# State-space stage: fewer GpSimd products in every fourth channel, rows of B ahead of xproj, bank P read in the last step

## The chip, the cores and the metric

The kernel runs as one program on one core of a Trainium2 chip. The metric is the device time in microseconds (us) of one execution, as the median of several runs. A profile of one execution gives the rows below.

## The reference, cut to what matters

The input x is (4, 512, 64, 64), float32. Layer 0 is a state-space block. After a group norm, the 64*64 positions are a sequence of L = 4096, and the 512 features are layer-normed and cut into four groups of 128; each group of each sample runs through the same small state-space model:

```python
xz = x @ in_proj.T ; xi, z = split(xz)          # 128 -> 2 x 256
xc = silu(causal_conv4(xi) + conv_b)
dbc = xc @ x_proj.T                             # dt (8), B (16), C (16)
dt = softplus(dt @ dt_proj.T + dt_b)
h[d,s] = exp(dt*A[d,s]) * h[d,s] + dt*xc * B[s] # over the sequence
y[d]   = sum_s h[d,s] * C[s] + xc*D
out = (y * silu(z)) @ out_proj.T + skip * x
```

The four groups are put together again, layer-normed, projected (512 to 512) and added to x. Layer 1 is an attention of linear cost and a quantised dense layer. The change is in layer 0 only.

## The kernel before, in words

The function mamba_stage holds layer 0. The work is cut into tiles of T = 512 positions. A body of the loop (there are 16) handles one tile of two samples, and in each tile the four feature groups ("channels") in turn: 8 channels in a body, 128 in all. Here channel 0, 1, 2 and 3 stand for the four groups, and a block is four channels; there are 32 blocks.

A channel has 16 steps, one for each state s. The 256 inner features stand as two halves m, and partitions hold two states beside one another, so that one step handles two scans of 128x512. In step s:

- ScalarE makes dA = exp(dt*A) for each half (L704) into one PSUM tile, as soon as the scan before has read it.
- VectorE makes the product u*B for step s+1 (L796, tile dbx; drive), then scans step s (L814, tile h). B comes from a PSUM bank bB, into which TensorE spreads a row pair (L554, spread). Bank kk serves states 2kk and 2kk+1.
- For the states of POOL_STEPS (3, 6, 8 and 15) GpSimd makes the product instead (L946, tile dbp, one buffer), in steps 0, 4, 6 and 13, from rows of B that SyncE loads (tile bq, b_load). The second, third and fourth wait until the scan of the one before has read dbp, the first for the last scan of the channel before.
- GpSimd multiplies h with C (L956, tile hc, weigh), up to HR = 4 steps behind.
- TensorE sums hc into yp (L564, total). GpSimd's weigh(4) needs the buffer that total(0) has read, and so on.

Each engine works off its own instructions in the order in which body writes them. Within a channel the next channel is prepared: TensorE convolves into banks P and Q in step 0 (conv), ScalarE makes xc in step 3, TensorE multiplies xc by x_proj (L468, xproj), adds the skip term (L559, skip_term, which needs VectorE's yg of step 3, L826), and totals states 0 and 1, all in its step 3. GpSimd makes lost, dt and u (L926, L932, L937) in steps 8 and 10, SyncE copies dt and then u into the layout of the scans (dt_twice, u_twice, four transfers each), and VectorE's product for state 0 of the next channel (in step 15) waits for u's. Row spreads kk = 2 and 3 stand in TensorE's steps 2 and 4, after the xproj of step 3 for the second.

Beside this the LayerNorms and the projection run in the steps called extra: in channel 0 VectorE subtracts the mean from bank P (centre, L785, 128x2048) and from bank Q, in channels 2 and 3 it adds a projected group to the residual from bank P and one from bank Q (post, L845). Bank P's are in its step 14 (EP_DVE), after that step's scans and so ahead of the product for state 0 of the next channel; bank Q's in step 15. In channel 2 GpSimd has the two scalings of LayerNorm as well (scaled, L898, 128x2048, steps 1 and 4).

Of the kernel before, what the change touches and what calls it, by code (L numbers as in the profile page):

```python
# [22 lines left out]
NPAIR = NS // 2  # L23
CPAIRS = 2
CPARTS = NPAIR // CPAIRS
CSTEPS = 2 * CPAIRS
POOL_STEPS = (3, 6, 8, 15)
POOL_AT = (0, 4, 6, 13)
LN = 2


def need(eng, sem, value):

    if isinstance(value, int) and value <= 0:
        return
    eng.wait_ge(sem, value)
# [190 lines left out]
def mamba_stage(nc, io, k, x1, cd):  # L227
# [12 lines left out]
    with ExitStack() as ctx:  # L240
        def sb(name, shape, dt=F32):
            return ctx.enter_context(nc.sbuf_tensor(name, shape, dt))
# [14 lines left out]
        dbc = [sb(f"dbc{j}", [P, T]) for j in range(2)]  # L257
# [4 lines left out]
        dbp = sb("dbp", [P, NM, T])  # L262
        h = [sb(f"h{j}", [P, NM, T]) for j in range(HR)]
        cq = [sb(f"cq{j}", [P, CPAIRS, T]) for j in range(2)]
        bq = sb("bq", [P, len(POOL_STEPS), T])
        hc = [sb(f"hc{j}", [P, NM, T]) for j in range(HR)]
        yg = sb("yg", [P, NM, T])
        ex, lost = u, yg
# [54 lines left out]
        def q_no(what, i, rel):  # L323
# [1 line left out]


        CONV_PE, XPROJ_PE, D_PE, OUT_PE, DT_PE, Z_PE, EP_PE, EQ_PE = 0, 3, 3, 4, 6, 11, 13, 14
        SPREAD_PE = {2: 2, 4: 3, 5: 4, 7: 5, 9: 6, 11: 7, 13: 8, 15: 9}
        XC_ACT, DBC_ACT, EXP_ACT, ONE_ACT, LN_ACT, Z_ACT = 3, 5, 8, 9, 10, 12
        SCALE1_ACT, SQ1_ACT, SQ2_ACT, RS1_ACT, RS2_ACT = (10, 10, 11, 11), 1, 2, 15, 0  # L330
        AFFINE1_ACT, AFFINE2_ACT = (4, 4, 6, 6), (8, 10, 10, 11)
        YG_DVE, OUT_DVE, REL_DVE, EP_DVE, EQ_DVE = 3, 6, 10, 14, 15
        LOST_POOL, DT_POOL, U_POOL, ROWS_POOL = 8, 10, 10, 11
        SCALED1_POOL, SCALED2_POOL, HALO_IN_POOL, HALO_OUT_POOL = 1, 4, 7, 12
        TOTAL = [[], [(1, NS - 2), (1, NS - 1)], [], [(0, 0), (0, 1)], [], [(0, 2), (0, 3)]] + [
            [(0, t - 2)] for t in range(6, NS)]
        ND = NS - len(POOL_STEPS)

        def by_dve(s):
            return sum(t not in POOL_STEPS for t in range(s))  # L340

        block = ctx.enter_context(nc.Block())

# [21 lines left out]
        def _(sp):  # L365
# [33 lines left out]
            def b_load(g, q):  # L399

                need(sp, dbp_ready, len(POOL_STEPS) * g)
                for a, s in enumerate(POOL_STEPS):
                    spread_rows(bq[:, a:a + 1, :], q, s // 2, 1, b_ld)

            def twice(to, src, done):
# [13 lines left out]
            def body(i, first, last):  # L419
                for ch in range(CH):  # L420
                    g, j, q = CH * i + ch, ch // KT, ch % 2
                    after = not (last and ch == CH - 1)
                    if not (first and ch == 0):
                        c_load(g, q, 1)
                    if ch % KT == 0 and not first:
                        store(i - 1, j, i, ch - 1)
                        if j:
                            load_xr(i, 0)
                        else:
                            load_xr(i - 1, 1)  # L430
                    c_load(g, q, 2)
                    if ch % KT == 0 and has_ln1(last, ch):
                        if not (first and ch == 0):
                            sp.wait_ge(Q_free, q_no("out", i, ch - 1) + 1)
                        load_xn(i + j, 1 - j)
                    if after:
                        rows_out(g + 1, i, ch + 1, 1 - q)
                    c_load(g, q, 3)
                    if after:
                        dt_twice(g + 1, 1 - q)  # L440
                        u_twice(g + 1, 1 - q)
                        c_load(g + 1, 1 - q, 0)
                        b_load(g + 1, 1 - q)

            load_xn(0, 0)
            sp.dma_start(xr[:, :, :], block_of(x, 0, 0)).then_inc(xr_ld, 16)
# [1 line left out]
            sp.wait_ge(c_out, 16)  # L448
            c_load(0, 0, 0)
            c_load(0, 0, 1)  # L450
            b_load(0, 0)
            dt_twice(0, 0)
            u_twice(0, 0)
            bodies(sp, body)
# [7 lines left out]
        def _(pe):  # L462
# [86 lines left out]
            def spread(g, kk, q):  # L549


                s = 2 * kk - 3
                need(pe, dbx_ready, ND * g + by_dve(s + 1) if kk > 1 else ND * (g - 1) + by_dve(s + NS + 1))
                mm(bB[kk % 2][:, :], k["sel"][:, kk, :], dbc[q][:, :], start=True, stop=True).then_inc(B_ready, 1)  # L554

            def skip_term(g, q):
                need(pe, yg_ready, g)
# [10 lines left out]
            def body(i, first, last):  # L568
                for ch, s, before, after in steps(first, last):
                    g = CH * i + ch  # L570
                    if after and s == CONV_PE:
                        for m in range(NM):
                            conv(i, ch + 1, m)
                    if after and s == XPROJ_PE:
                        xproj(i, ch + 1)
                    if s == D_PE:
                        skip_term(g, ch % 2)
                    for back, t in TOTAL[s]:
                        if before or not back:
# [25 lines left out]
            xproj(0, 0)  # L605
            step_size(0, 0)
            for kk in range(2):
                spread(0, kk, 0)
            gate(0, 0)
            bodies(pe, body)  # L610
            for s in range(2):
# [167 lines left out]
        def _(dve):  # L779
# [8 lines left out]
            def drive(n, s, ch, g):  # L788

                if s == 0:  # L790
                    dve.wait_ge(u_ld, 64 * (g + 1))
                if s % 2 == 0 or s - 1 in POOL_STEPS:
                    dve.wait_ge(B_ready, NPAIR * g + s // 2 + 1)
                need(dve, scan_done, NM * (n - 1))
                b = (ND * ch + by_dve(s)) % 2
                tt(dbx[b][:, :, :], u2[ch % 2][:, s % 2, :, :], bB[s // 2 % 2][:, :].unsqueeze(1).broadcast_to([P, NM, T]),  # L796
                   ALU.mult).then_inc(dbx_ready, 1)

            def scans(n, s, ch, g, at):

                if s in POOL_STEPS:
                    a = POOL_STEPS.index(s)
                    dve.wait_ge(dbp_ready, len(POOL_STEPS) * g + a + 1)
                    src = dbp
                else:
                    dve.wait_ge(dbx_ready, ND * g + by_dve(s) + 1)
                    src = dbx[(ND * ch + by_dve(s)) % 2]
# [53 lines left out]
            def body(i, first, last):  # L861
                for ch, s, before, after in steps(first, last):
                    g = CH * i + ch
                    n = NS * g + s
                    if s < NS - 1:
                        if s + 1 not in POOL_STEPS:
                            drive(n + 1, s + 1, ch, g)
                    elif after:
                        drive(n + 1, 0, ch + 1, g + 1)
                    scans(n, s, ch, g, i % PAIRS * CH + ch)  # L870
# [7 lines left out]

            centre(Q_ready, Q_free, 0, bQ, xn[0])
            positive(0)  # L880
            drive(0, 0, 0, 0)
            bodies(dve, body)
            LAST = BODIES - 1
            gated(NG - 1, LAST, CH - 1, NG)
# [8 lines left out]
        def _(pool):  # L893
# [45 lines left out]
            def drive(g, q, a):  # L939
                s = POOL_STEPS[a]  # L940
                if a == 0:
                    pool.wait_ge(b_ld, 32 * len(POOL_STEPS) * (g + 1))
                    pool.wait_ge(u_ld, 64 * (g + 1))

                need(pool, scan_done, NM * (NS * (g if a else g - 1) + POOL_STEPS[a - 1] + 1))
                tt(dbp[:, :, :], u2[q][:, s % 2, :, :],  # L946
                   bq[:, a, :].unsqueeze(1).broadcast_to([P, NM, T]), ALU.mult).then_inc(dbp_ready, 1)

            def weigh(n, g, s):
# [9 lines left out]
            def body(i, first, last):  # L959
                for ch, s, before, after in steps(first, last):  # L960
# [1052 lines left out]
```

## Time and profile before

| | us |
|---|---|
| median of 3 runs | 11400.96 (11392.08 to 11407.11) |
| profiled execution | 11409.0 |
| its span | 11407.3 |
| VectorE busy | 9541.7 (84%) |
| TensorE busy | 9321.1 (82%) |
| GpSimd busy | 8037.8 (70%) |
| ScalarE busy | 6683.6 (59%) |

A span is from the first instruction to the last. Busy time is that of instructions that compute; waits are not in it. The state-space stage takes up to some 8305 us of the span, and layer 1 the rest. PE is TensorE's matmul, DVE VectorE, ACT ScalarE, POOL GpSimd.

### The profile page before, as it was taken

Reading aid. Unit: us, or ns where it says so; the run is one execution under the profiler, and the core shown is the slowest. Engines: PE = TensorE matmul, PEld = TensorE weight load, DVE = VectorE, ACT = ScalarE, POOL = GpSimd, SP = SyncE. Lnnn points to the kernel's source line nnn. Section 1 sums busy time; section 2 is a strip of 40 time slices with the busy share of each in tenths; the row PEclk is TensorE's granted clock in tenths of the full one; section 3 lists DMA queues with packets and bytes.
Section 4 is the critical chain, followed back from the end, with each engine's and each line's share of the span. In section 5 each row is a group of like instructions: output and inputs, shape, how many; then the busy total and the mean of one; then the engine's idle time right before and its main releaser. Section 6 shows DMA issues by size and latency. Waiting matters only on the chain. (4 is left out here: it accounts for less than half of the span.)

```text
span 11407.3 us, 125234 instructions
## 1 busy us (share of the span) xinstructions
PE 9321.1 (82%) x28836; PEld 3801.1 (33%) x28836; DVE 9541.7 (84%) x9102; ACT 6683.6 (59%) x10154; POOL 8037.8 (70%) x4118
## 2 busy tenths in 40 slices
PE   3887888888888888888888888888769888888887
PEld 1222222222222222222222222222235555555554
DVE  5998898998989999999889998998947777777776
ACT  3677676766766767677767676777623333333332
POOL 2888888888888889888888888888822233332322
PEclk8899999999999999999999999999989999999998
DMA  5333334333434344333333443333310000000000
GB/s 168 91 94 93 98 95 102 97 99 90 101 89 101 94 106 101 94 96 95 96 96 97 103 103 92 96 95 97 90 51 27 24 24 24 24 24 25 26 24 20
DMA packets 525406, 902.30 MB, mean 79 GB/s; under 512 B 65400, under 2 KB 203808, under 8 KB 522400
## 3 DMA queue, kind: packets, MB, share of 16 engines
q1 hardware_dynamic: 524576, 893.08, 30.5%
q8 instruction: 296, 4.85, 0.2%
q14 instruction: 534, 4.37, 0.1%
HBM read 545.76 MB, written 75.50 MB: 54 GB/s over the span
## 5 line engine op out<-in xcount | busy, mean ns | idle before, releaser
L956 POOL TENSOR_TENSOR hc<-h,cq 128x1024 f32<-128x1024 f32 x2048 | 4801.9, 2361 | 789.9 <-DVE h L814 627.6
L704 ACT ACTIVATE dA<-dt,A 128x512 f32<-128x512 f32 x4096 | 2781.8, 687 | 2339.2 <-DVE h L814 2302.8
L814 DVE TENSOR_TENSOR_SCAN h<-dA,state,dbx 128x512 f32<-128x512 f32 x3072 | 3732.3, 1266 | 277.4 <-ACT dA L704 274.4
L564 PE MATMUL yp<-hc,both 128*64 128x512 f32 x8192 | 2254.9, 646 | 964.3 <-POOL hc L956 963.5
L796 DVE TENSOR_TENSOR dbx<-u,bB 128x1024 f32<-128x1024 f32 x1536 | 1872.0, 1219 | 359.9 <-PE bB L554 219.1
L1916 POOL TENSOR_TENSOR a_half<-a_l 128x256 f32<-128x256 f32 x256 | 193.5, 756 | 1728.5 <-DVE a_l L1777 1728.5
L814 DVE TENSOR_TENSOR_SCAN h<-dA,state,dbp 128x512 f32<-128x512 f32 x1024 | 1255.6, 1268 | 91.4 <-POOL dbp L946 91.4
L946 POOL TENSOR_TENSOR dbp<-u,bq 128x1024 f32<-128x1024 f32 x512 | 1207.3, 2358 | 154.6 <-DVE h L814 95.7
L564 PEld LDWEIGHTS yp<-hc,both 128*64 128x64 f32 x8192 | 452.2, 139 | 2542.9 <-POOL hc L956 1649.2
L554 PE MATMUL bB<-dbc,sel 128*128 128x512 f32 x2048 | 1293.1, 717 | 3.3 <-DVE dbx L796 3.3
L468 PE MATMUL bP<-xc,w_xp 128*128 128x512 f32 x512 | 368.5, 859 | 486.1 <-ACT xc L660 486.1
L554 PEld LDWEIGHTS bB<-dbc,sel 128*128 128x128 f32 x2048 | 334.5, 205 | 926.1 <-issue 738.3
L1280 PE MATMUL a_pr<-a_up,a_wo 128*128 128x512 f32 x1024 | 507.8, 642 | 4.9 <-POOL a_up L1918 4.9
L1702 DVE TENSOR_TENSOR a_prd<-a_q,a_k 128x512 f32<-128x512 f32 x512 | 498.9, 1034 | 7.9 <-PE a_bg L1344 7.9
L704 ACT ACT_TABLE_LOAD x382 | 490.1, 1283 | 6.7
L1906 POOL TENSOR_TENSOR a_X<-a_X,a_qn 128x512 f32<-128x512 f32 x128 | 215.7, 1713 | 391.4 <-DVE a_qn L1678 391.4
L468 PE MATMUL bP<-xn,w_tap 128*128 128x512 f32 x1024 | 468.1, 600 | 15.5 <-ACT xn L648 9.9
L1777 DVE TENSOR_TENSOR a_l<-a_wb,a_v 128x512 f32<-128x512 f32 x512 | 329.2, 684 | 177.2 <-PE a_wb L1384 144.9
L468 PE MATMUL bQ<-xn,w_tap 128*128 128x512 f32 x1024 | 460.5, 592 | 1.0 <-ACT sq L642 1.0
L710 ACT ACTIVATE state<-h 128x2 f32 (+1 forms) x2047 | 389.0, 190 | 0.0
L559 PE MATMUL yp<-xc,ddiag 128*128 128x512 f32 x512 | 328.3, 777 | 35.6 <-DVE yg L826 35.0
L468 PEld LDWEIGHTS bP<-xc,w_xp 128*128 128x128 f32 x512 | 113.3, 245 | 679.1 <-ACT xc L659 512.5
(244 smaller groups left out, 14533.8 us busy)
## 6 DMA issues: line engine op xcount, KB each, us to landing
cq<-cd SPq DMA_DIRECT2D x1024, 256.0 KB, 4.0
bq<-cd SPq DMA_DIRECT2D x1024, 128.0 KB, 4.2
dt<-dt SPq DMA_DIRECT2D x512, 256.0 KB, 4.4
u<-u SPq DMA_DIRECT2D x512, 256.0 KB, 4.8
xs<-in_x_dram SPq DMA_DIRECT2D x16, 2048.0 KB, 7.7
xn<-in_x_dram SPq DMA_DIRECT2D x32, 1024.0 KB, 5.4
xr<-in_x_dram SPq DMA_DIRECT2D x32, 1024.0 KB, 5.3
x<-xr SPq DMA_DIRECT2D x32, 1024.0 KB, 5.7
```

The costliest lines, as they stand in the source:

```text
L468: ins = mm(bank[:, :], w, v, start=(a == 0), stop=(a == last))
L554: mm(bB[kk % 2][:, :], k["sel"][:, kk, :], dbc[q][:, :], start=True, stop=True).then_inc(B_ready, 1)
L564: ins = mm(yp[m * HALF:(m + 1) * HALF, s % 2, :], k["both"][:, :], hc[s % HR][:, m, :], start=False, stop=(s >= NS - 2))
L704: A(dA[:, m, :], dt2[q][:, s % 2, m, :], ACT.Exp, scale=k["A"][:, s % 2 * NM + m, s // 2:s // 2 + 1]).then_inc(dA_ready, 1)
L710: A(kept[:, s % 2, :, s // 2:s // 2 + 1], h[s % HR][:, :, T - 1:T], ACT.Copy).then_inc(st_saved, 1)
L796: tt(dbx[b][:, :, :], u2[ch % 2][:, s % 2, :, :], bB[s // 2 % 2][:, :].unsqueeze(1).broadcast_to([P, NM, T]), ALU.mult).then_inc(dbx_ready, 1)
L814: nc.vector.tensor_tensor_scan(h[s % HR][:, m, :], dA[:, m, :], src[:, m, :], start, ALU.mult, ALU.add).then_inc(scan_done, 1)
L946: tt(dbp[:, :, :], u2[q][:, s % 2, :, :], bq[:, a, :].unsqueeze(1).broadcast_to([P, NM, T]), ALU.mult).then_inc(dbp_ready, 1)
L956: tt(hc[s % HR][:, :, :], h[s % HR][:, :, :], cq[part % 2][:, kk % CPAIRS, :].unsqueeze(1).broadcast_to([P, NM, T]), ALU.mult).then_inc(hc ...
L1280: ins = mm(bank, wt, mv, start=(a == 0), stop=(a == last))
L1702: ins = tt(prd[:, x % 2, a, :].rearrange("p (s t) -> p s t", s=NB), q[:, c, n * W:(n + 1) * W].unsqueeze(1).broadcast_to([P, NB, W]), kx[: ...
L1777: tt(l2[:, n % 2, :], wb[n % 2][:, :], v[:, c, :], ALU.mult).then_inc(wb_free, 1)
```

## The change

GpSimd's states are listed for each of the four channels. In channel 2 states 3 and 6 go to VectorE, so GpSimd makes two products (states 8 and 15, in steps 6 and 13). Counters of products are computed by two functions. TensorE's spread for kk = 2 moves from step 2 to step 1, that for kk = 3 from step 4 to step 3, and spreads of the same channel stand ahead of xproj, skip term and totals within a step. VectorE's bank P read moves from step 14 to step 15, so behind the product for state 0 of the next channel and the last scans.

```diff
-POOL_STEPS = (3, 6, 8, 15)
-POOL_AT = (0, 4, 6, 13)
+POOL_STEPS = ((3, 6, 8, 15), (3, 6, 8, 15), (8, 15), (3, 6, 8, 15))
+POOL_AT = ((0, 4, 6, 13), (0, 4, 6, 13), (6, 13), (0, 4, 6, 13))
...
-        bq = sb("bq", [P, len(POOL_STEPS), T])
+        bq = sb("bq", [P, max(len(a) for a in POOL_STEPS), T])
...
-        SPREAD_PE = {2: 2, 4: 3, 5: 4, 7: 5, 9: 6, 11: 7, 13: 8, 15: 9}
+        SPREAD_PE = {1: 2, 3: 3, 5: 4, 7: 5, 9: 6, 11: 7, 13: 8, 15: 9}
...
-        YG_DVE, OUT_DVE, REL_DVE, EP_DVE, EQ_DVE = 3, 6, 10, 14, 15
+        YG_DVE, OUT_DVE, REL_DVE, EP_DVE, EQ_DVE = 3, 6, 10, 15, 15
...
+        def by_pool(i, rel, s=0):
+            blocks, c = divmod(rel, KT)
+            return 2 * BLOCK_POOL * i + (BLOCK_POOL * blocks + sum(len(a) for a in POOL_STEPS[:c])
+                                         + sum(t < s for t in POOL_STEPS[c]))
+
+        def by_dve(i, rel, s=0):
+            blocks, c = divmod(rel, KT)
+            return 2 * BLOCK_DVE * i + (BLOCK_DVE * blocks + sum(NS - len(a) for a in POOL_STEPS[:c])
+                                        + sum(t not in POOL_STEPS[c] for t in range(s)))
...
-                need(sp, dbp_ready, len(POOL_STEPS) * g)
-                for a, s in enumerate(POOL_STEPS):
+                need(sp, dbp_ready, by_pool(i, rel))
+                for a, s in enumerate(POOL_STEPS[rel % KT]):
                     spread_rows(bq[:, a:a + 1, :], q, s // 2, 1, b_ld)
...
                             conv(i, ch + 1, m)
+                    kk = SPREAD_PE.get(s, -1)
+                    if 0 <= kk < NPAIR:
+                        spread(i, ch, kk)
                     if after and s == XPROJ_PE:
                         xproj(i, ch + 1)
...
-                    kk = SPREAD_PE.get(s, -1)
-                    if 0 <= kk < NPAIR:
-                        spread(g, kk, ch % 2)
-                    elif kk >= NPAIR and after:
+                    if kk >= NPAIR and after:
...
-                if s % 2 == 0 or s - 1 in POOL_STEPS:
+                if s % 2 == 0 or s - 1 in POOL_STEPS[rel % KT]:
                     dve.wait_ge(B_ready, NPAIR * g + s // 2 + 1)
...
-                    for a in range(len(POOL_STEPS)):
-                        if s == POOL_AT[a]:
-                            drive(g, ch % 2, a)
+                    for a, at in enumerate(POOL_AT[c]):
+                        if s == at:
+                            drive(g, i, ch, a)
```

## Rows read from the trace of the kernel before

**Rows 1.** Windows view, 29 whole blocks: busy time of each engine, clock, DMA.
```profile
712.90:8061.70 7348.80, 6020.56 (x15312) 1944.70 (x15312) 6647.52 (x5743) 5119.89 (x8180) 6472.29 (x2784) 0.92 0.39 97
```
**Rows 2.** Groups by line, VectorE, same stretch: busy, mean ns, idle before, releasers.
```profile
L796 DVE TENSOR_TENSOR dbx<-u,bB 128x1024 f32<-128x1024 f32 x1392 | 1696.5, 1219 | 311.4 <-PE bB L554 198.3 <-DMA u<-u 57.3 <-issue 25.3
L814 DVE TENSOR_TENSOR_SCAN h<-dA,state,dbp 128x512 f32<-128x512 f32 x929 | 1139.2, 1268 | 86.7 <-POOL dbp L946 86.7
...
L785 DVE TENSOR_TENSOR xn<-xn,bP 128x2048 f32<-128x2048 f32 x29 | 65.9, 2274 | 17.7 <-PE bP L468 17.7
...
L845 DVE SCALAR_TENSOR_TENSOR xr<-bP,pb,xr 128x512 f32<-128x512 f32 x58 | 43.0, 741 | 25.0 <-PE bP L468 23.0
```
**Rows 3.** Groups by line, GpSimd, same stretch.
```profile
L956 POOL TENSOR_TENSOR hc<-h,cq 128x1024 f32<-128x1024 f32 x1856 | 4351.8, 2361 | 718.4 <-DVE h L814 571.4 <-PE yp L564 146.6
```
**Rows 4.** Timeline, VectorE, channels 1, 2, 3, 0: start, length, idle before.
```profile
4088.86 1.22 DVE L796 TENSOR_TENSOR dbx<-u,bB 128x1024 f32<-128x1024 f32 x1 [2.84 <-PE bB L554]
...
4150.34 1.22 DVE L796 TENSOR_TENSOR dbx<-u,bB 128x1024 f32<-128x1024 f32 x1 [1.20 <-PE bB L554]
...
4189.22 1.22 DVE L796 TENSOR_TENSOR dbx<-u,bB 128x1024 f32<-128x1024 f32 x1 [0.66 <-DMA u<-u]
...
4204.30 1.22 DVE L796 TENSOR_TENSOR dbx<-u,bB 128x1024 f32<-128x1024 f32 x1 [1.39 <-PE bB L554]
...
4277.93 1.22 DVE L796 TENSOR_TENSOR dbx<-u,bB 128x1024 f32<-128x1024 f32 x1 [1.30 <-PE bB L554]
...
4313.34 1.22 DVE L796 TENSOR_TENSOR dbx<-u,bB 128x1024 f32<-128x1024 f32 x1
```
**Rows 5.** Timeline, GpSimd, the same channels.
```profile
4087.05 4.67 POOL L956 TENSOR_TENSOR hc<-h,cq 128x1024 f32<-128x1024 f32 x2 [3.81 <-PE yp L564]
4092.53 2.36 POOL L946 TENSOR_TENSOR dbp<-u,bq 128x1024 f32<-128x1024 f32 x1 [0.81 <-DVE h L814]
...
4147.15 2.38 POOL L946 TENSOR_TENSOR dbp<-u,bq 128x1024 f32<-128x1024 f32 x1
...
4158.60 2.38 POOL L946 TENSOR_TENSOR dbp<-u,bq 128x1024 f32<-128x1024 f32 x1
...
4177.38 2.36 POOL L937 TENSOR_TENSOR u<-dt,xc 128x1024 f32<-128x1024 f32 x1
...
4218.56 2.36 POOL L946 TENSOR_TENSOR dbp<-u,bq 128x1024 f32<-128x1024 f32 x1 [1.26 <-DVE h L814]
...
4276.11 4.67 POOL L956 TENSOR_TENSOR hc<-h,cq 128x1024 f32<-128x1024 f32 x2 [1.70 <-PE yp L564]
4281.60 2.37 POOL L946 TENSOR_TENSOR dbp<-u,bq 128x1024 f32<-128x1024 f32 x1 [0.81 <-DVE h L814]
...
4300.50 2.37 POOL L937 TENSOR_TENSOR u<-dt,xc 128x1024 f32<-128x1024 f32 x1
```
**Rows 6.** Timeline, TensorE, xproj and what follows it, the same channels.
```profile
4079.17 3.75 PE L468 MATMUL bP<-xc,w_xp 128*128 128x512 f32 x4 [5.28 <-ACT xc L660]
4082.72 3.08 PE L559 MATMUL yp<-xc,ddiag 128*128 128x512 f32 x4
...
4141.90 2.53 PE L468 MATMUL bP<-xc,w_xp 128*128 128x512 f32 x4 [3.69 <-ACT xc L660]
4144.22 3.05 PE L559 MATMUL yp<-xc,ddiag 128*128 128x512 f32 x4
4147.20 1.94 PE L564 MATMUL yp<-hc,both 128*64 128x512 f32 x8
...
4206.45 1.95 PE L468 MATMUL bP<-xc,w_xp 128*128 128x512 f32 x4 [2.29 <-ACT xc L660]
...
4269.53 3.62 PE L468 MATMUL bP<-xc,w_xp 128*128 128x512 f32 x4 [4.69 <-ACT xc L660]
```
**Rows 7.** Windows view, channel 1's and channel 3's xproj; the clock is the third-last number.
```profile
4079.10:4082.90 3.80, 3.73 (x5) 1.69 (x6) 3.32 (x4) 3.07 (x5) 3.80 (x2) 0.50 0.19 57
...
4206.40:4211.00 4.60, 3.89 (x10) 1.38 (x10) 4.60 (x5) 2.68 (x4) 3.03 (x2) 1.00 0.00 0
```

More of the change, by code:

```diff
@@ L336, in mamba_stage @@
             [(0, t - 2)] for t in range(6, NS)]
-        ND = NS - len(POOL_STEPS)
-        def by_dve(s):
-            return sum(t not in POOL_STEPS for t in range(s))
+        BLOCK_POOL = sum(len(a) for a in POOL_STEPS)
+        BLOCK_DVE = KT * NS - BLOCK_POOL
+        def by_pool(i, rel, s=0):
[6 more added lines that the diff above has]
+                                        + sum(t not in POOL_STEPS[c] for t in range(s)))
         block = ctx.enter_context(nc.Block())
@@ L397, in c_load, with b_load @@
                 spread_rows(cq[part % 2], q, NS + part * CPAIRS, CPAIRS, c_ld[part % 2])
-            def b_load(g, q):
-                need(sp, dbp_ready, len(POOL_STEPS) * g)
-                for a, s in enumerate(POOL_STEPS):
+            def b_load(i, rel, q):
+                need(sp, dbp_ready, by_pool(i, rel))
+                for a, s in enumerate(POOL_STEPS[rel % KT]):
                     spread_rows(bq[:, a:a + 1, :], q, s // 2, 1, b_ld)
@@ L442, in body @@
                         c_load(g + 1, 1 - q, 0)
-                        b_load(g + 1, 1 - q)
+                        b_load(i, ch + 1, 1 - q)
             load_xn(0, 0)
@@ L450, in _ @@
             c_load(0, 0, 1)
-            b_load(0, 0)
+            b_load(0, 0, 0)
             dt_twice(0, 0)
@@ L547, in extra_Q, with spread @@
                 in_Q(q_no("e", i, ch), pairs)
-            def spread(g, kk, q):
+            def spread(i, rel, kk):
                 s = 2 * kk - 3
-                need(pe, dbx_ready, ND * g + by_dve(s + 1) if kk > 1 else ND * (g - 1) + by_dve(s + NS + 1))
-                mm(bB[kk % 2][:, :], k["sel"][:, kk, :], dbc[q][:, :], start=True, stop=True).then_inc(B_ready, 1)
+                need(pe, dbx_ready, by_dve(i, rel, s + 1) if kk > 1 else by_dve(i, rel - 1, s + NS + 1) if rel or not isinstance(i, int) or i else 0)
+                mm(bB[kk % 2][:, :], k["sel"][:, kk, :], dbc[rel % 2][:, :], start=True, stop=True).then_inc(B_ready, 1)
             def skip_term(g, q):
@@ L580, in body @@
                             total(g - back, t)
-                    kk = SPREAD_PE.get(s, -1)
-                    if 0 <= kk < NPAIR:
-                        spread(g, kk, ch % 2)
-                    elif kk >= NPAIR and after:
+                    if kk >= NPAIR and after:
                         if kk == NPAIR:
                             pe.wait_ge(P_free, p_no("xproj", i, ch + 1) + 1)
-                        spread(g + 1, kk - NPAIR, 1 - ch % 2)
+                        spread(i, ch + 1, kk - NPAIR)
                     if before and s == OUT_PE:
@@ L607, in _ @@
             for kk in range(2):
-                spread(0, kk, 0)
+                spread(0, 0, kk)
             gate(0, 0)
@@ L786, in centre, with drive, scans @@
                     .then_inc(free, 1)
-            def drive(n, s, ch, g):
+            def drive(n, s, i, rel, g):
                 if s == 0:
                     dve.wait_ge(u_ld, 64 * (g + 1))
-                if s % 2 == 0 or s - 1 in POOL_STEPS:
+                if s % 2 == 0 or s - 1 in POOL_STEPS[rel % KT]:
                     dve.wait_ge(B_ready, NPAIR * g + s // 2 + 1)
                 need(dve, scan_done, NM * (n - 1))
-                b = (ND * ch + by_dve(s)) % 2
-                tt(dbx[b][:, :, :], u2[ch % 2][:, s % 2, :, :], bB[s // 2 % 2][:, :].unsqueeze(1).broadcast_to([P, NM, T]),
+                b = by_dve(0, rel, s) % 2
+                tt(dbx[b][:, :, :], u2[rel % 2][:, s % 2, :, :], bB[s // 2 % 2][:, :].unsqueeze(1).broadcast_to([P, NM, T]),
                    ALU.mult).then_inc(dbx_ready, 1)
[L799 to L803, printed above, removed]
+            def scans(n, s, i, ch, at):
+                if s in POOL_STEPS[ch % KT]:
+                    dve.wait_ge(dbp_ready, by_pool(i, ch, s + 1))
                     src = dbp
                 else:
-                    dve.wait_ge(dbx_ready, ND * g + by_dve(s) + 1)
-                    src = dbx[(ND * ch + by_dve(s)) % 2]
+                    dve.wait_ge(dbx_ready, by_dve(i, ch, s + 1))
+                    src = dbx[by_dve(0, ch, s) % 2]
                 need(dve, st_saved, n - HR + 1)
@@ L865, in body @@
                     if s < NS - 1:
-                        if s + 1 not in POOL_STEPS:
-                            drive(n + 1, s + 1, ch, g)
+                        if s + 1 not in POOL_STEPS[ch % KT]:
+                            drive(n + 1, s + 1, i, ch, g)
                     elif after:
-                        drive(n + 1, 0, ch + 1, g + 1)
-                    scans(n, s, ch, g, i % PAIRS * CH + ch)
+                        drive(n + 1, 0, i, ch + 1, g + 1)
+                    scans(n, s, i, ch, i % PAIRS * CH + ch)
                     if before and s == YG_DVE:
@@ L880, in _ @@
             positive(0)
-            drive(0, 0, 0, 0)
+            drive(0, 0, 0, 0, 0)
             bodies(dve, body)
@@ L937, in step_input, with drive @@
                 tt(u[:, :, :], dt[:, :, :], xc[q][:, :, :], ALU.mult).then_inc(u_ready, 1)
-            def drive(g, q, a):
-                s = POOL_STEPS[a]
+            def drive(g, i, rel, a):
+                s = POOL_STEPS[rel % KT][a]
                 if a == 0:
-                    pool.wait_ge(b_ld, 32 * len(POOL_STEPS) * (g + 1))
+                    pool.wait_ge(b_ld, 32 * by_pool(i, rel, NS))
                     pool.wait_ge(u_ld, 64 * (g + 1))
-                need(pool, scan_done, NM * (NS * (g if a else g - 1) + POOL_STEPS[a - 1] + 1))
-                tt(dbp[:, :, :], u2[q][:, s % 2, :, :],
+                need(pool, scan_done, NM * (NS * g + POOL_STEPS[rel % KT][a - 1] + 1 if a else
+                                            NS * (g - 1) + POOL_STEPS[(rel - 1) % KT][-1] + 1))
+                tt(dbp[:, :, :], u2[rel % 2][:, s % 2, :, :],
                    bq[:, a, :].unsqueeze(1).broadcast_to([P, NM, T]), ALU.mult).then_inc(dbp_ready, 1)
```

## The prediction

> **What bounds the kernel now.** I read the windows view first, over 29 whole blocks of the state-space stage [rows 1]: a block takes 7348.8 / 29 = 253.4 us, VectorE is busy for 6647.5 us of the stretch (90%) and GpSimd for 6472.3 (88%). Two engines so near each other hold one another up, so a busy share alone decides nothing. The groups by line say what VectorE waits for [rows 2]: 198.3 us for the spread rows of B, which is 6.8 us per block; 86.7 us for GpSimd's products (3.0 per block); 57.3 us for the transfers of u; and 17.7 and 23.0 us for bank P (0.6 and 0.8). Then I walked through one block, channels 1, 2, 3 and 0, in the timelines. VectorE waits for B 2.84 us in channel 1, 1.20 in channel 2, 1.39 in channel 3 and 1.30 in channel 0, together 6.73, so this block is a typical one [rows 4].
>
> GpSimd's timeline shows what is harder to see [rows 5]. It idles in the first half of a channel, but from its third product (state 8, step 6) it has no idle worth naming until u is done. From u's end to VectorE's next product lie 4189.22 - (4177.38 + 2.36) = 9.5 us in channel 2 [rows 4, 5], the transfers. So the start of GpSimd's product for state 8 sets u, u sets the transfers, and they set the next channel: VectorE's product for state 0 ends its wait on them. I call that start the anchor. A gain on VectorE before the anchor counts only as far as the anchor comes earlier. Two things hold the anchor: the scan of state 6 (VectorE), and GpSimd's own queue ahead of it, in which weigh(4) waits for TensorE's total(0) (3.81 us of idle in channel 1, 1.70 in channel 0). Over the whole stretch these waits are 146.6 us [rows 3], 5.1 per block.
>
> **Spreads earlier.** Spread kk = 2 no longer stands behind the totals of states 14 and 15, kk = 3 no longer behind xproj, skip term and totals. Both have their rows of B early enough: what kk = 3 waits for is the product for state 2 (state 3 in channel 2), made in VectorE's steps 1 and 2, while TensorE sits idle before xproj for 5.28, 3.69, 2.29 and 4.69 us in the four channels [rows 6]. So the spread (about 1.0 us, an estimate: two matmul passes over 512 columns, half of xproj's four in 1.95) goes into idle time. No instruction is added on TensorE. I take all 6.73 us of waits for B as gone. What is late next is the anchor, by channel:
>
> - Channel 1: the scan of state 6 could be 2.84 us earlier. GpSimd idles only 0.81 before the anchor [rows 5], so if weigh(4) stays where it is, 0.81 is the gain; if weigh(4) moves too, 2.84. I take 1.6.
> - Channel 3: the wait (1.39) is early, at the product for state 4, and weigh(3), which waits for that scan, moves with it. The anchor waits for VectorE there (1.26 idle). Gain 1.39.
> - Channel 0: GpSimd idles 0.81 before the anchor, and the wait removed is 1.30; weigh(4) waited on TensorE. Between 0.81 and 1.30, I take 1.1.
>
> Between the ends stands weigh(4), and so how long xproj and skip term take on TensorE. The clock decides that. After 5.28 us of idle xproj takes 3.75 us and the granted clock in it is 0.50, that is 1.2 GHz; after 2.29 us it takes 1.95 us at 1.00, that is 2.4 GHz [rows 6, 7]. The idle stretches become 1.0 to 1.1 us shorter, and are then about 4.2, 2.6, 1.2 and 3.6 us. I take about half of what the fast clock would give.
>
> The Trainium skill ("TensorE: Matmul & The Clock Gate", section "What's actually happening") says that the gate opens and closes with how busy TensorE has lately been and knows only two speeds; the trace agrees, with 0.50 and 1.00. By that rule the spread inside the gap speaks for more of the fast clock, and the sum would lie at the upper ends above, which is the first rival's time.
>
> **Two products off GpSimd in channel 2.** They are 2 x 2.36 us of GpSimd [rows 5] against 2 x 1.22 of VectorE, some 1.13 each on its path, since instructions overlap by 0.1 [rows 2, 4]. The product for state 3 is made in GpSimd's step 0, before a wait for VectorE's scans, so its absence is idle time. The product for state 6 (4147.15) lies in the stretch without idle: the anchor (4158.60) could start 2.36 earlier. But weigh(4) would then be due at 4147.15, and total(0) ends near 4147.20 + 1.1 = 4148.3, with weigh(4) at 4148.5: 1.35 of the 2.36 is lost, gain 1.0. Skip term needs yg, which VectorE makes after step 3's scans and so 1.13 later for the added product: its current start at 4144.22 [rows 6] just holds. If skip term took the 1.9 us of a fast clock, the full 2.36 would nearly come. I take 1.6. VectorE's own path in channel 2 loses 1.13 x 2, but gains the 3.0 us wait for the product of state 8 and 1.2 for B [rows 2, 4], so it has slack; the transfers end last there. Without the slack the cost would be 2.3 us a block, 72 us. SyncE issues four row transfers fewer for channel 2, behind u's and so on nobody's path: nothing.
>
> **Bank P in the last step.** Before, centre or post stood between the scans of state 14 and the product for state 0, partly inside the wait for u. The wait for u is 0.66 us after post in channel 2 [rows 4]. Now post comes after the last scans, and the wait for u grows by its length; so it costs its 0.74 us in channels 2 and 3, twice [rows 2]: 1.5. In channel 0 centre takes 2.27. There u's transfers land by the 9.5 us at 4300.50 + 2.37 + 9.5 = 4312.4, and the product starts at 4313.34 [rows 4, 5]: 0.95 comes back, cost 1.3. Against this the wait for bank P in channel 0, 0.6 per block, is gone [rows 2]; post's (0.8 per block) was mostly cover for the transfers and I count nothing. The move lets the scans of state 15 and GpSimd's last weigh go earlier, without effect on the next anchor. TensorE's convolution for the next channel needs bank P free; it also needs bank Q, which was read in step 15 before, and its result is used in step 3. I cost that at nothing; if it delayed xc it would cost up to 2.2 us in channel 1. Total for the move: 2.8 - 0.6 = 2.2 us a block, bounds 0 (u's transfers not binding, then only order changes) and 3.8 (the whole lengths, nothing returned).
>
> **Sum.** Anchors: 1.6 + 1.6 + 1.4 + 1.1 = 5.7 us per block. Less 2.2: 3.5. Times 32 blocks: 112 us. From the profiled execution's 11409.0 that gives 11297; it lies 8 us above the median of the runs, so 11289, which I round to 11290. With the lower ends (0.81 + 1.0 + 1.39 + 0.81 = 4.0, less 2.2) it is 1.8 per block, 58 us, 11343. Layer 1 isn't touched.
>
> **Rivals.**
> The anchor comes fully forward. TensorE's clock stays at 2.4 GHz through xproj and skip term in every channel, weigh(4) never holds GpSimd, and anchors gain 2.84 + 2.36 + 1.39 + 1.30 = 7.9 us; less 2.2 is 5.7, times 32 is 182 us: 11219. For it: the fast clock after 2.29 us of idle in channel 3. Against: 4.2 us of idle remain in channel 1, close to the 4.69 after which xproj still took 3.62 in channel 0 [rows 6].
>
> The waits only change their name. TensorE is no faster, yg in channel 2 comes late (the added product ahead of it) and takes that channel's gain, and the anchors gain 0.8, 0, 1.4 and 0.8 = 3.0; the move costs 2.8 because bank P's wait had been cover as well. 0.2 per block, 6 us: 11395, no change. For it: the skip term's start in channel 2 leaves yg no slack.
>
> Slower: reading bank P late. If u's transfers, not the rows of B, decide every channel and anchors don't move, the move's price stands alone: 0.74 + 0.74 + 1.3 = 2.8 us less what bank P's wait gives (0.6) is 2.2 a block, +70 us: 11471. It decides as soon as anchors gain under 2.2 us per block. For it: the wait for u is there already, 57.3 us over the stretch [rows 2], with post as its cover. Against: GpSimd's idle of 0.81, 1.26 and 0.81 before the anchor is VectorE's doing and can go.
>
> That the change does not do what it says: a spread that isn't earlier because its wait for a product holds TensorE's queue. It would show as idle TensorE before bB, and xproj late; with 2.29 us or more of idle before xproj in every channel [rows 6] I give it no chance of its own and leave it within the slower case.
>
> **How the numbers follow.** Forecast 0.60 (11290, from 11235 to 11370), full gain 0.15, names change 0.13, slower 0.12. A difference of 0.2% (23 us) is about what measurement can tell from none. Faster by more: 0.60 + 0.15 + 0.05 of the third = 0.80; within: 0.08; slower: 0.12. The range goes from 11205 to 11380: about a tenth is left out on top and some at the bottom.
>
> **What would show it.** In the profile after: VectorE's waits for B near zero (from 6.8 per block); waits for GpSimd's product small in channel 2; instead waits for u's transfers before the product for state 0, larger than 2.0 per block, and waits for dA in step 13 kept. The anchor, counted from the first scan of its channel, 1.1 to 1.6 us earlier. xproj after 4 us of idle in channel 1 still slow would show the lower end. A block of 249.9 us is the forecast; 253 or more proves it wrong. It is wrong in its reasons if VectorE's idle time goes down by the waits for B alone and no wait for u appears.

## The result, and the profile after

The changed kernel takes 11317.86 us (median of 4 runs, 11314.92 to 11334.56) against 11402.12 before (4 runs): ratio 0.9931 [0.9916, 0.9947], 84 us or 0.7% faster. Forecast was 11290, range 11205 to 11380. The profiled execution took 11334.56 us. So the time lies in the range; whether the reasons hold is another matter, and the trace splits it. The first line is the windows view of the changed kernel over 29 blocks, which answers to [rows 1], then come groups by line of VectorE in the same stretch, which answer to [rows 2] (busy, mean ns, then idle before and its releasers), and GpSimd's weigh, which answers to [rows 3]:

```profile
713.20:8017.70 7304.50, 5954.18 (x15312) 1955.36 (x15312) 6720.91 (x5801) 5119.31 (x8179) 6336.56 (x2727) 0.92 0.38 96
```

```profile
L824 DVE TENSOR_TENSOR_SCAN h<-dA,state,dbx 128x512 f32<-128x512 f32 x2900 | 3527.0, 1266 | 149.6 <-ACT dA L715 149.1 <-POOL hc L967 0.5
L807 DVE TENSOR_TENSOR dbx<-u,bB 128x1024 f32<-128x1024 f32 x1450 | 1767.8, 1219 | 342.2 <-DMA u<-u 268.8 <-issue 36.3
L824 DVE TENSOR_TENSOR_SCAN h<-dA,state,dbp 128x512 f32<-128x512 f32 x813 | 997.0, 1268 | 27.2 <-POOL dbp L957 25.4
...
L796 DVE TENSOR_TENSOR xn<-xn,bP 128x2048 f32<-128x2048 f32 x29 | 65.5, 2259 | 0.0
L855 DVE SCALAR_TENSOR_TENSOR xr<-bQ,pb,xr 128x512 f32<-128x512 f32 x58 | 43.5, 751 | 60.0 <-PE bQ L479 59.8
L855 DVE SCALAR_TENSOR_TENSOR xr<-bP,pb,xr 128x512 f32<-128x512 f32 x58 | 42.1, 725 | 0.0
```

```profile
L967 POOL TENSOR_TENSOR hc<-h,cq 128x1024 f32<-128x1024 f32 x1857 | 4350.5, 2359 | 859.7 <-DVE h L824 710.6 <-PE yp L575 145.9
```

The stretch is 44.3 us shorter (7348.8 to 7304.5; 52.8 in a second execution), not the 101 that 3.5 us per block would make. VectorE's own account closes. It is busy for 73.4 us more, the added products. Its idle time (the length of the stretch less its busy time) falls from 701 to 584 us: the waits for B (198.3) have gone (the view of tile bB has none of VectorE) and bank P's (40.7) are 0, those for GpSimd's products fall by 61, those for dA ahead of the scans with dbx by 106 (from 254.9 to 149.1); but the waits for u go from 57.3 to 268.8, and those for bank Q, 2.7 before, are 59.8 in channels 2 and 3 and 4.6 in channel 0. 73 more work less 118 of idle is the 44.

The other part of the gain lies where nothing was changed. From the last scan to the end of the program it took 3115 us before and takes 3087 now: 28 us, in layer 1.

One channel 3 of the changed kernel shows the chain: GpSimd (the anchor is its product at 6462.81, then u), VectorE at the end of the channel, and TensorE.

```profile
6456.96 4.68 POOL L967 TENSOR_TENSOR hc<-h,cq 128x1024 f32<-128x1024 f32 x2
6462.81 2.35 POOL L957 TENSOR_TENSOR dbp<-u,bq 128x1024 f32<-128x1024 f32 x1 [1.16 <-DVE h L824]
...
6481.69 2.35 POOL L947 TENSOR_TENSOR u<-dt,xc 128x1024 f32<-128x1024 f32 x1
```

```profile
6493.65 1.22 DVE L807 TENSOR_TENSOR dbx<-u,bB 128x1024 f32<-128x1024 f32 x1 [2.04 <-DMA u<-u]
6494.78 2.45 DVE L824 TENSOR_TENSOR_SCAN h<-dA,state,dbp 128x512 f32<-128x512 f32 x2
6497.15 0.73 DVE L855 SCALAR_TENSOR_TENSOR xr<-bP,pb,xr 128x512 f32<-128x512 f32 x1
6499.48 0.75 DVE L855 SCALAR_TENSOR_TENSOR xr<-bQ,pb,xr 128x512 f32<-128x512 f32 x1 [1.60 <-PE bQ L479]
```

```profile
6452.04 1.96 PE L479 MATMUL bP<-xc,w_xp 128*128 128x512 f32 x4 [1.07 <-ACT xc L671]
...
6486.40 1.97 PE L575 MATMUL yp<-hc,both 128*64 128x512 f32 x4 [5.36 <-POOL hc L967]
...
6490.17 4.63 PE L479 MATMUL bP<-y,w_proj 128*128 128x512 f32 x8
6494.73 1.08 PE L575 MATMUL yp<-hc,both 128*64 128x512 f32 x4
6495.74 3.70 PE L479 MATMUL bQ<-y,w_proj 128*128 128x512 f32 x8
```

From u's end (6484.04) to the product for state 0 it is 9.6 us, as before. Then come the last scans and post from bank P, and then VectorE waits for bank Q, whose projection stands on TensorE behind bank P's and ends at 6499.4. TensorE had idled 5.36 us for GpSimd ahead of the totals and the spread that stand before them. In the windows view (the granted clock is the third-last number) the 5.6 us after that gap have 0.50, so 1.2 GHz, and the stretch of bank P's projection 0.78, a mean of both speeds. Bank P's projection takes 4.63 us, bank Q's, with as many matmuls, 3.70:

```profile
6486.40:6492.00 5.60, 5.60 (x9) 1.92 (x10) 4.81 (x4) 3.56 (x8) 5.60 (x3) 0.50 1.03 234
6490.10:6494.90 4.80, 4.80 (x11) 1.94 (x11) 2.76 (x4) 1.52 (x4) 4.80 (x3) 0.78 1.05 227
```

### The profile page after: what moved, and what is told of

It reads as the page before. It is cut to its first block and busy times, and to the rows that moved or that the text cites. A ratio compares the mean times of both kernels' runs of the same rounds, so it can differ in the third digit from the quotient of the medians.

```text
span 11332.8 us, 125232 instructions
## 1 busy us (share of the span) xinstructions
PE 9241.7 (82%) x28836; PEld 3807.0 (34%) x28836; DVE 9622.3 (85%) x9166; ACT 6683.5 (59%) x10154; POOL 7887.5 (70%) x4054
## 5 line engine op out<-in xcount | busy, mean ns | idle before, releaser
L824 DVE TENSOR_TENSOR_SCAN h<-dA,state,dbx 128x512 f32<-128x512 f32 x3200 | 3891.9, 1266 | 160.8 <-ACT dA L715 160.3
L807 DVE TENSOR_TENSOR dbx<-u,bB 128x1024 f32<-128x1024 f32 x1600 | 1950.6, 1219 | 385.5 <-DMA u<-u 303.0
L565 PE MATMUL bB<-dbc,sel 128*128 128x512 f32 x2048 | 1247.1, 694 | 73.8 <-DVE dbx L807 73.7
L957 POOL TENSOR_TENSOR dbp<-u,bq 128x1024 f32<-128x1024 f32 x448 | 1054.5, 2354 | 105.8 <-DVE h L824 55.4
L824 DVE TENSOR_TENSOR_SCAN h<-dA,state,dbp 128x512 f32<-128x512 f32 x896 | 1098.7, 1268 | 28.9 <-POOL dbp L957 27.0
L565 PEld LDWEIGHTS bB<-dbc,sel 128*128 128x128 f32 x2048 | 365.6, 206 | 888.8 <-issue 598.8
L479 PE MATMUL bP<-xc,w_xp 128*128 128x512 f32 x512 | 332.9, 785 | 304.3 <-ACT xc L671 304.3
L936 POOL TENSOR_TENSOR yg<-u,yg 128x1024 f32<-128x1024 f32 x128 | 302.0, 2359 | 34.2 <-ACT yg L696 34.2
```

Source lines behind the costliest of these rows:

```text
L479: ins = mm(bank[:, :], w, v, start=(a == 0), stop=(a == last))
L565: mm(bB[kk % 2][:, :], k["sel"][:, kk, :], dbc[rel % 2][:, :], start=True, stop=True).then_inc(B_ready, 1)
L807: tt(dbx[b][:, :, :], u2[rel % 2][:, s % 2, :, :], bB[s // 2 % 2][:, :].unsqueeze(1).broadcast_to([P, NM, T]), ALU.mult).then_inc(dbx_read ...
L957: tt(dbp[:, :, :], u2[rel % 2][:, s % 2, :, :], bq[:, a, :].unsqueeze(1).broadcast_to([P, NM, T]), ALU.mult).then_inc(dbp_ready, 1)
```

## The experiments

All runs in one table. "29 blocks" is the time from the first scan of the third block to that of the block 29 on; "layer 1" is from the last scan's start to the end. Both are from one profiled execution; in the two of the changed kernel they differ by 8.5 and 3 us. The ratio is of time to the kernel before on the same chip.

| kernel | median us | ratio [95%] | 29 blocks | layer 1 |
|---|---|---|---|---|
| before | 11402 | 1 | 7348.8 | 3115 |
| changed | 11318 | 0.9931 [0.9916, 0.9947] | 7304.5 | 3087 |
| 1 spreads only | 11361 | 0.9965 [0.9953, 0.9977] | 7335.2 | 3082 |
| 2 products only | 11433 | 1.0030 [1.0018, 1.0041] | 7393.3 | 3075 |
| 3 bank P only | 11468 | 1.0058 [1.0044, 1.0072] | 7403.7 | 3116 |
| 4 spreads, products | 11304 | 0.9914 [0.9900, 0.9927] | 7270.6 | 3085 |
| 5 changed, again | 11323 | 0.9933 [0.9919, 0.9947] | 7296.0 | 3084 |
| 6 counters only | 11369 | 0.9971 [0.9961, 0.9982] | 7352.3 | 3084 |
| 7 bank Q in step 13 | 11265 | 0.9884 [0.9869, 0.9900] | 7253.3 | 3070 |
| 8 less behind anchor | 11191 | 0.9816 [0.9801, 0.9831] | 7181.7 | 3080 |
| 9 less ahead of anchor | 11322 | 0.9932 [0.9916, 0.9947] | 7299.4 | 3081 |
| 10 before, eight waits | 11366 | 0.9972 [0.9959, 0.9984] | 7338.5 | 3081 |
| 11 bank Q in 13, P read in 14 | 11265 | 0.9882 [0.9867, 0.9898] | 7234.5 | 3086 |
| 12 as 11, P's group in 12 | 11243 | 0.9862 [0.9847, 0.9877] | 7222.4 | 3083 |

**1 to 4: the parts.** Each undoes parts of the change, 3 makes one line's change in the kernel before:

```diff
 1  POOL_STEPS = ((3, 6, 8, 15),) * 4 ; EP_DVE = 14
 2  SPREAD_PE = {2: 2, 4: 3, ...}, behind xproj and totals ; EP_DVE = 14
 3  before, with EP_DVE = 15
 4  changed, with EP_DVE = 14
```

> Only the spreads of rows of B move; four products and bank P in step 14 stay. Anchor theory (a gain on VectorE counts only as far as GpSimd's product for state 8 starts earlier): the waits for B, 6.8 us per block, go, but the anchors of channels 1, 3 and 0 gain about 1.2 + 1.4 + 1.1 and channel 2's, which GpSimd's own queue holds, nothing: 3.7 us per block, 118 us, about 11283. Rival (VectorE is the bound, each wait removed is time): 6.8 x 32 = 218 us, about 11185.

> Only the two products of channel 2 move to VectorE. Anchor theory: 1.0 to 1.6 us per block from channel 2's anchor, 32 to 51 us, about 11360. Rival (VectorE the bound): 3.0 of wait for GpSimd's product gone, 2.3 of work added, 0.7 per block, 22 us, about 11380.

> Only the read of bank P moves to step 15. Anchor theory: post and centre come to stand behind the wait for u, 2.8 us per block of cost less 0.6 to 1.4 of bank P's own wait: 1.4 to 2.2 per block, 45 to 70 us slower, about 11460. Rival (the wait for bank P is time lost): 1.4 per block gained, about 11357.

> Spreads and products move, bank P is read in step 14 as before. Anchor theory, if the move of bank P costs its 2.2 us per block: 70 us faster than the changed kernel, about 11248. Rival: in the faster kernel VectorE comes to step 14 before TensorE has filled bank P (in the changed kernel bank P's projection of channel 3 ends 54.8 us after the channel's first scan, VectorE's scans of state 14 end at 51.5), so that it waits 3.3 us there in front of the product for state 0, which u's transfers allow at 53.8: 1.7 per such channel given back, about 11318 or slower than the changed kernel.

Spreads alone gave 14 us in the stretch, far under either theory. Centre and post from bank P in that kernel, by line:

```profile
L796 DVE TENSOR_TENSOR xn<-xn,bP 128x2048 f32<-128x2048 f32 x29 | 66.4, 2288 | 63.0 <-PE bP L479 63.0
...
L855 DVE SCALAR_TENSOR_TENSOR xr<-bP,pb,xr 128x512 f32<-128x512 f32 x58 | 43.6, 751 | 171.7 <-PE bP L479 171.7
```

Most of what the waits for B lost (198.3 to 43.6 us) came back as waits for bank P: 234.7 us, 8.1 per block, against 1.4 before [rows 2]. VectorE comes earlier to step 14 than TensorE's projection does. Products alone made the kernel slower. In its channel 2 the product for state 6, now VectorE's, needs the rows of spread kk = 3, still behind xproj and totals. Over the 29 channels 2 the waits for B are 109 us there, and 39 in the kernel before; the second row is one of them:

```profile
L807 DVE TENSOR_TENSOR dbx<-u,bB 128x1024 f32<-128x1024 f32 x1451 | 1768.9, 1219 | 362.4 <-PE bB L565 256.9 <-DMA u<-u 37.1 <-issue 35.0
```

```profile
4176.22 1.22 DVE L807 TENSOR_TENSOR dbx<-u,bB 128x1024 f32<-128x1024 f32 x1 [3.58 <-PE bB L565]
```

I had not seen that the products may move only if the spread does: apart, the spreads gain 14 us of the stretch and the products lose 44; together they gain 78. The read of bank P alone costs 55 us of the stretch, 1.9 per block, where the anchor theory had 1.4 to 2.2. The waits for u rise as it said:

```profile
L796 DVE TENSOR_TENSOR dbx<-u,bB 128x1024 f32<-128x1024 f32 x1392 | 1697.4, 1219 | 422.0 <-PE bB L554 195.1 <-DMA u<-u 174.0 <-issue 22.1
```

On top of the other two it costs only 34 us of the stretch (25 by the second execution), and 0.0017 of the ratio, with overlapping intervals: with bank P read in step 14, VectorE waits 214 us for it there, the rival that the expectation named:

```profile
L796 DVE TENSOR_TENSOR xn<-xn,bP 128x2048 f32<-128x2048 f32 x29 | 66.4, 2288 | 64.7 <-PE bP L479 64.7
...
L855 DVE SCALAR_TENSOR_TENSOR xr<-bP,pb,xr 128x512 f32<-128x512 f32 x58 | 43.6, 751 | 149.7 <-PE bP L479 149.7
```

The spreads or the products together with the read of bank P, without the third, were not run.

**5, 6 and 10: layer 1.** 6 is the changed code with all three moves undone, so that only the counters are computed in another way. 10 is the kernel before with

```diff
+            for _ in range(8):
+                pe.wait_ge(xg_ready, KT)   # end of TensorE's part of mamba_stage
```

> The changed kernel itself, beside the others. In its first profile the stretch of 29 blocks was 44 us shorter than before, but layer 1, which the change doesn't touch, was 28 us shorter as well. If layer 1's share belongs to the program and not to the execution, it is within a few us of 3087 us from the last scan to the end again (before: 3115), and the time is about 11318.

> The changed kernel's code with every one of its three moves undone: four products in each channel, spreads in steps 2 and 4 behind xproj, bank P in step 14. Only the way in which counters are computed differs from the kernel before. If the code's layout is what made layer 1 shorter, layer 1 takes 3075 to 3090 us from the last scan (before 3115), the 29 blocks stay at 7349, and the time is 25 to 30 us under before, about 11370. Rival (layer 1 varies by execution or follows from the moves): 3115 and 11400.

> The kernel before with eight waits that are long fulfilled at the end of TensorE's part of the state-space stage. They cost nothing themselves; they shift the instructions of layer 1 by eight places, about what the new counters add (TensorE executes 9 more register instructions in a body of the loop). If the place of the code decides layer 1's time, it moves by 10 us or more from 3115 us, as likely down as up. Rival (the counters do something else): 3115 and about 11397.

Layer 1's time goes with the program, not with the execution, and not with what the change is for: 3115 and 3116 in the two programs with TensorE's code as before, 3070 to 3087 in all others, among them one that differs from the kernel before by eight waits that are fulfilled when reached. These eight waits are worth 33 us (0.9972). One group of TensorE's matmuls in layer 1 shows where most of it sits: "issue" is idle time in which nothing the profile shows was waited for. The kernel before, the changed one, 6 and 10:

```profile
L1301 PE MATMUL a_pr<-a_qn_hi,a_wq_hi 128*128 128x512 f32 x512 | 177.7, 468 | 51.9 <-issue 35.2 <-DVE a_qn_lo L1683 11.1 <-ACT a_q L1498 5.7
```

```profile
L1312 PE MATMUL a_pr<-a_qn_hi,a_wq_hi 128*128 128x512 f32 x512 | 172.0, 458 | 32.8 <-issue 16.0 <-DVE a_qn_lo L1694 11.1 <-ACT a_q L1509 5.7
```

```profile
L1312 PE MATMUL a_pr<-a_qn_hi,a_wq_hi 128*128 128x512 f32 x512 | 171.8, 458 | 32.3 <-issue 15.5 <-DVE a_qn_lo L1694 11.1 <-ACT a_q L1509 5.7
```

```profile
L1302 PE MATMUL a_pr<-a_qn_hi,a_wq_hi 128*128 128x512 f32 x512 | 172.1, 458 | 31.9 <-issue 15.1 <-DVE a_qn_lo L1684 11.1 <-ACT a_q L1499 5.7
```

19 to 20 us of issue are gone in all three, and 6 of busy time. The idle time is made of single gaps of 1.6 to 3.2 us: 16 of them in the kernel before and in 3, eight in each of the other programs. The DMA view from the last scan to the end, whose kind "instruction" is by its name the loading of the engines' instructions, has as many fewer transfers on one queue. The kernel before (3 is the same), then the changed one (all others are the same):

```profile
q8 instruction: 120, 1.97, 0.3%
```

```profile
q8 instruction: 112, 1.84, 0.3%
```

In the kernel before, each of the eight gaps that the others don't have holds one transfer of that queue. So what TensorE's program has ahead of layer 1 decides how often instructions are loaded there. That it is their loading for which TensorE waits in the gaps fits all 14 traces but was not tested, and why eight places more or fewer decide it stays open.

**7, 11 and 12: the projections.** TensorE's groups for banks P and Q in steps 13 and 14 become

```diff
 7  Z_PE, EP_PE, EQ_PE = 11, 13, 13 ; EP_DVE = 15
11  Z_PE, EP_PE, EQ_PE = 11, 13, 13 ; EP_DVE = 14
12  Z_PE, EP_PE, EQ_PE = 11, 12, 13 ; EP_DVE = 14
```

> The changed kernel with TensorE's group for bank Q in step 13, right behind bank P's, instead of step 14. Theory (behind the read of bank P, VectorE now waits for bank Q, 2.1 us per block): bank Q's projection ends 1.1 us earlier, the wait falls to about 0 to 1 per block, 30 to 60 us faster than the changed kernel, about 11270. Rival: the spread and totals behind it come later, so that yp or the rows for state 0 are waited for: no gain or slower.

> Spreads and products moved, bank Q's group in TensorE's step 13, and bank P read in VectorE's step 14 as in the kernel before. If the read in step 15 costs its 1.2 us per block also when bank Q is early: about 40 us faster than the run with bank Q in step 13 alone (ratio 0.9884 to before), 0.985. Rival: bank P's projection still ends 3 us after VectorE gets there, and nothing or a loss comes of it: 0.988 to 0.990.

> As the run before it, with bank P's group in TensorE's step 12 as well, so that bank P is full when VectorE has done the scans of state 14. Theory: post and centre go back inside the wait for u, up to 2.2 us per block less than with bank Q in step 13 alone, ratio to before 0.982 to 0.985. Rival: the projection in step 12 delays the totals and the spread of the rows for the next channel's state 0 behind it, so that VectorE's product for state 0 waits for B: 0.988 or worse.

One step for bank Q gives 0.9884 against 0.9931: about 55 us, 43 to 51 of it in the stretch. Bank Q's wait falls from 59.8 to 6.4 us and the waits for u stay (280.6):

```profile
L807 DVE TENSOR_TENSOR dbx<-u,bB 128x1024 f32<-128x1024 f32 x1450 | 1767.2, 1219 | 349.6 <-DMA u<-u 280.6 <-issue 20.5 <-PE bB L565 12.3
...
L855 DVE SCALAR_TENSOR_TENSOR xr<-bQ,pb,xr 128x512 f32<-128x512 f32 x58 | 43.2, 745 | 6.7 <-PE bQ L479 6.4
```

Reading bank P in step 14 then makes no difference in the time (0.9882), as the rival said: VectorE waits for bank P instead (193 us with centre's), and not for u. The stretch is 19 us shorter than in 7, but layer 1 is 16 us longer. The row of post in 11:

```profile
L855 DVE SCALAR_TENSOR_TENSOR xr<-bP,pb,xr 128x512 f32<-128x512 f32 x58 | 43.6, 751 | 155.5 <-PE bP L479 155.5
```

Filling it a step earlier does a little: 12 is the fastest version that computes everything, 0.9862 [0.9847, 0.9877], 156 us under the kernel before, and 75 to 80 under the changed one. At the end of a channel 3 VectorE's timeline has post inside the wait for u, without a wait for the bank:

```profile
4425.98 0.73 DVE L855 SCALAR_TENSOR_TENSOR xr<-bP,pb,xr 128x512 f32<-128x512 f32 x1
4428.79 1.22 DVE L807 TENSOR_TENSOR dbx<-u,bB 128x1024 f32<-128x1024 f32 x1 [2.08 <-DMA u<-u]
```

But of the 2.2 us per block hoped for over kernel 7 it has 1.1 (30.9 / 29). TensorE, done early with its projections and convolutions, idles longer before xproj (512 us over the stretch, 267 in the changed kernel) and comes to it at 1.2 GHz; GpSimd's waits for TensorE's totals go from 145.9 to 249.9 us. That this is what took the other half is argued: no run has the early projections without the gap. TensorE and the windows view, channel 3 (clock third-last):

```profile
4386.50 3.75 PE L479 MATMUL bP<-xc,w_xp 128*128 128x512 f32 x4 [4.39 <-ACT xc L671]
```

```profile
4386.00:4390.00 4.00, 3.50 (x4) 1.51 (x5) 4.00 (x5) 3.11 (x5) 3.33 (x2) 0.50 0.00 0
```

Against 1.07 us of idle and 1.96 of xproj in the changed kernel's channel 3. The anchor of channel 3 starts 24.1 us after the first scan there, and 22.7 in the changed kernel (means of 29 channels).

**8 and 9: is the anchor real?** Both leave out a part of GpSimd's work, 2.3 us in a channel, 8 behind the anchor in all four, 9 ahead of it in three:

```diff
 8  tt(lost[:, :, 0:1], ex[:, :, 0:1], lost[:, :, 0:1], ALU.subtract)   # was [:, :, :]
 9  w = 1 if s == 6 else T                                             # columns of dbp
```

> The changed kernel with GpSimd's tile lost made for one column of each half only (the rounding correction of dt is left out elsewhere): 2.3 us less GpSimd work in step 8 of every channel, behind the anchor and ahead of u. Anchor theory: u and its transfers come 2.3 us earlier in each channel; the waits for u (9.3 per block) go, until VectorE's own path and the banks' projections end last; 5 to 8 us per block, 160 to 250 us, about 11110. Rival (VectorE or TensorE holds the channel, GpSimd has slack): under 60 us.

> The changed kernel with GpSimd's product for state 6 made for one column of each half only (the rest of that product is left out, in channels 0, 1 and 3): 2.3 us less GpSimd work in step 4, ahead of the anchor. Anchor theory: the anchor waits for VectorE's scan of state 6 in channels 0 and 3 and for TensorE's total(0) in channel 1, GpSimd only idles longer; under 30 us of gain, about 11300. Rival (GpSimd's whole work counts, wherever it lies): as much per channel as the run with less work behind the anchor gave, 132 us for four channels, so 99 us for three, about 11220.

9 takes 188 us off GpSimd in the stretch (6336.6 to 6149.0) and the stretch loses 5; the time is that of the changed kernel run again, 11322 against 11323. Its weigh idles 181.6 us longer (859.7 to 1041.3). 8 takes 242 us off and the stretch loses 123 (the time 132, where 160 to 250 were expected). That is the difference in kind that the theory asks for, but half of the size:

```profile
L968 POOL TENSOR_TENSOR hc<-h,cq 128x1024 f32<-128x1024 f32 x1857 | 4351.4, 2360 | 1041.3 <-DVE h L824 810.3 <-PE yp L575 230.3
```

```profile
L967 POOL TENSOR_TENSOR hc<-h,cq 128x1024 f32<-128x1024 f32 x1857 | 4357.7, 2360 | 984.6 <-DVE h L824 834.6 <-PE yp L575 145.1
```

The first is 9, the second 8. In 8 weigh waits 124 us more for VectorE's scans: once GpSimd has 2.3 us less to do, it catches up with VectorE before u, and the rest is idle. Of 8.3 us less work in a block, the way from the anchors to u's end is only 3.3 us shorter (84.5 to 81.2), so between these two points GpSimd and VectorE are near balance.

## Why the prediction was right, and where it was wrong

**The anchor moved as forecast; that it alone counts was not right.** The starts of GpSimd's product for state 8, counted from the channel's first scan (means of 29 channels in the two profiles): channel 1 from 25.7 to 24.2 us, gain 1.5 (forecast 1.6); channel 2 from 30.1 to 28.6, 1.5 (1.6); channel 3 from 24.2 to 22.7, 1.5 (1.4); channel 0 from 24.3 to 23.0, 1.3 (1.1). Sum 5.8 against 5.7. Runs 8 and 9 show that work of GpSimd ahead of the anchor is free and that work behind it isn't. They don't show that nothing else counts. With the starts of the scans and the ends of u, the traces cut a block into three parts, each summed over its four channels (us):

| kernel | first scan to anchor | anchor to u's end | u's end to the next first scan | block |
|---|---|---|---|---|
| before | 104.3 | 84.9 | 64.2 | 253.4 |
| changed | 98.5 | 84.5 | 68.8 | 251.9 |
| 3 bank P only | 103.9 | 84.9 | 66.5 | 255.3 |
| 4 spreads, products | 98.5 | 84.6 | 67.6 | 250.7 |
| 7 bank Q in step 13 | 99.1 | 84.6 | 66.4 | 250.1 |
| 12 | 102.0 | 84.3 | 62.8 | 249.0 |

Run 12 has its anchors 3.5 us a block later than the changed kernel and is the fastest of these, because of the third part.

**Waits for B: right.** From 6.8 us per block to none.

**TensorE's clock: half, as taken.** In channel 1 the mean idle time before xproj fell from 5.66 to 4.02 us and xproj from 3.71 to 3.33, still slow; in channel 3 it takes 1.95 after 1.08 us of idle. The upper ends of the first rival weren't reached. All 14 traces grant 0.50 or 1.00 of the clock and nothing between. The rule taken from the Trainium skill ("TensorE: Matmul & The Clock Gate", "What's actually happening"), two speeds that follow how busy TensorE has lately been, agrees with that and with every stretch shown here. What I had not carried over is that the idle time doesn't vanish. TensorE waits for GpSimd's hc for 1010 us of the stretch instead of 869, and gaps like that of 5.36 us put the start of bank P's projection at the slow clock: over the stretch the mean of its matmuls goes from 602 to 733 ns (695 in the second execution), though its instructions are the same. Bank Q's stays at 605.

**The end of a channel: here the sum failed.** The sum takes what the anchors gain and lets all of it through to the next channel, less 2.2 us for the move of bank P's read. That price was about right: the move costs 1.9 alone (run 3), and 0.9 to 1.2 on top of the other two (run 4 against the two executions of the changed kernel). What the sum put at nothing is how late TensorE fills the banks behind u: it asked for u's transfers and for bank P's wait as it was, and never priced bank Q, which is read right behind. The way from u's end to the next first scan is 4.6 us a block longer, not 2.2, and in run 4, where bank P is read as before, it is 3.4 longer already. Counted from u's end, bank Q's projection ends at 12.9 and 12.8 us in channels 2 and 3 before and at 14.7 and 15.5 in the changed kernel: it did not come forward with the anchors. In run 4 the price shows as the wait for bank P (214 us, 7.4 a block against 1.4), in the changed kernel as the wait for bank Q (59.8 / 29 = 2.1). Per block, 5.8 at the anchors and 0.3 behind them, less 4.6, is the 1.5 measured (1.8 in the second execution), where the sum had 3.5. Run 7 takes bank Q's wait away and gets 1.5 to 1.8 back.

**The total: nearer than its reasons, by luck.** 1.5 to 1.8 us per block are 49 to 58 us for 32 blocks, half of the 112 forecast. The measured 84 has 28 to 31 us of layer 1 in it, which I had called untouched and which run 10 gives to a kernel without the change (33 us). Without that the time would have been about 11348: in the range, but at twice the error.

**The signs.** A block was to take 249.9 us, and 253 or more would have proved the forecast wrong; it takes 251.9 (251.6 in the second execution), between the two. Waits for u did appear, 9.3 us per block. One sign failed: the waits for dA of state 13 were to be kept, and they fell from 159 to 74 us over the stretch.

**The rivals.** The slower one, that anchors gain less than 2.2 us, fell with 5.8, though run 3 shows its mechanism, +71 us, when the read is moved alone. "Waits only change their name" has the wrong time (11395) and the wrong gain at the anchors (3.0), but it names what happened at the end of a channel: run 1 is its case, with bank P in the place of B. The full gain needed 7.9 us at the anchors and had 5.8.

## What to carry to other kernels

Where two engines are both near 90% busy, look for the point from which one of the queues runs without idle: its work ahead of that point is free (9), while the same work behind it isn't (8). Then ask what else has to be ready where the saved time is to arrive: here TensorE's two projections had not come forward, and they kept more than half of the gain. Parts of a change that feed one another have to be timed together and apart: here one part alone cost 44 us of the stretch, the other gave 14, both together gave 78. And a change of code can move the time of a stage that it doesn't touch, here by 0.3% of the whole, so a gain of that size needs the split of the profile by stage, or a control that only shifts the code.

## What was not expected of the hardware

Eight fulfilled waits at the end of one stage made the next stage 34 us shorter (3115 to 3081), with eight transfers of instructions fewer (120 to 112). TensorE's matmuls right after an idle gap of 4.39 or 5.36 us were granted 0.50 of the clock, right after one of 1.07 took the time of the full clock, so that doing TensorE's work earlier (12) made the next matmuls slower (3.75 against 1.96 us).
